# A graph attention layer on one core: a constant written by GpSimd, and the last step in halves and quarters

## The chip, the cores and the metric

The kernel runs on one core of one Trainium2 chip. The metric is the device time of the program in microseconds (us); lower is better. An execution is also recorded by the hardware profiler, and the rows below are from such a record.

## What is computed

Each of 6250 nodes has 128 features and each of 100,000 edges has 128 features; edges are sorted by their destination. After a layer norm and a relu, a graph attention layer with 4 heads of 32 features sums over the edges of each node, once the rows of the source nodes and once the projected edge features, each weighted by its own softmax.

```
h_src = (X @ W_src.T).reshape(n, H, D)
h_dst = (X @ W_dst.T).reshape(n, H, D)
e = _leaky_relu(e_src[src] + e_dst[dst])
a = _edge_softmax(e, dst, n)
h_neigh = jax.ops.segment_sum(a[:, :, None] * h_src[src], dst, num_segments=n)
e2 = _leaky_relu(e_edge + e_dst[dst])
a2 = _edge_softmax(e2, dst, n)
h_edge_agg = jax.ops.segment_sum(a2[:, :, None] * h_edge, dst, num_segments=n)
return x + h_dst + h_neigh + h_edge_agg
```

## The kernel before

**Node stage.** The first 40 us compute a table in HBM with one row of 136 numbers per node (projected features and two attention terms). GpSimd builds `ident` and the iotas, and then issues 24 gathers of raw rows of `x` (`raw_gather`, L507), for the first 24 tiles of edges, whose rows are computed on the spot instead of being fetched from the table. After them it centers six tiles of those rows (L523), waits for the table (`table_out`) and goes on with gathers from the table (L535).

**Edge stage.** Edges are cut in 49 chunks of 16 tiles of 128 edges. 100,000 edges fill 48 chunks and 1696 edges of the last one, which is 13 tiles and 32 edges of a 14th; the rest is padding. GpSimd issues one gather for each tile (14 in the last chunk), 128 rows each, 782 in all with the raw ones. `over` writes the steps out three at a time (`BUFS`), the middle ones in a hardware loop, the last four by themselves. A step is one chunk, and every engine does its part of it in a fixed order:

- VectorE, `softmax(d)`: waits for the chunk's gathers and for `he` (edge projections from ScalarE), makes the logits (L1080 to L1085), takes running maxima by scans (L1093 to L1127), and, when the weights have come back from TensorE through `wt_ps`, the messages in two halves of 8 tiles (L1153 to L1157). Between the scans it divides and finishes the output window sums of the chunk two steps earlier (`divide` L1041 to L1046, `finish` L1057 and L1059).
- TensorE: in step c it adds up the messages of chunk c-1 by one-hot matrices (`aggregate`, L678, with a carry matmul L688 at the end of each half), between them the small matmuls that the softmax of chunk c needs (L646, L652, L658, L664, L668), and then turns and projects chunk c+1 (L620, L632, L633). After the last step it adds up the last chunk's messages. A float32 matmul shows as two rows in the trace, so 8 tiles are x16.
- ScalarE: copies out of PSUM (L822, L833), the exponentials (L846, L849), and the two window sums of chunk c-1 (`window_out`, L855).
- SyncE: loads for later chunks and, in `store_windows` (L418 to L423), two stores of 128 output rows per chunk. Each reads its row number from SBUF into a register (L421) and waits until the store before it has landed, since neighbouring windows overlap.

After the last step VectorE waits for all messages, then does `divide` and `finish` for the last two chunks, 47 and 48 (counted from 0), both halves of a window pair at once; SyncE stores four windows, and the flag for unsorted input is read (L459), which ends the program.

## Time and profile before

| | us |
|---|---|
| median of 3 runs | 1031.4 (1030.11 to 1031.65) |
| the profiled execution, its own time | 1028.89 |
| its span, first to last instruction | 1027.1 |
| TensorE busy | 897.6 |
| VectorE busy | 795.6 |
| GpSimd busy | 754.6 |
| ScalarE busy | 348.0 |

The profiled execution's own time is 1.8 us above its span. Busy shares alone do not name the limit here: an engine can be called idle for a fixed piece between two instructions that nobody else causes.

### The profile page before, as it was taken

Reading aid. Unit: us, or ns where it says so; the run is one execution under the profiler, and the core shown is the slowest. Engines: PE = TensorE matmul, PEld = TensorE weight load, DVE = VectorE, ACT = ScalarE, POOL = GpSimd, SP = SyncE. Lnnn points to the kernel's source line nnn. Section 1 sums busy time; section 2 is a strip of 40 time slices with the busy share of each in tenths; the row PEclk is TensorE's granted clock in tenths of the full one; section 3 lists DMA queues with packets and bytes.
Section 4 is the critical chain, followed back from the end, with each engine's and each line's share of the span. In section 5 each row is a group of like instructions: output and inputs, shape, how many; then the busy total and the mean of one; then the engine's idle time right before and its main releaser. Section 6 shows DMA issues by size and latency. Waiting matters only on the chain.

```text
span 1027.1 us, 21883 instructions
## 1 busy us (share of the span) xinstructions
PE 897.6 (87%) x5620; PEld 750.5 (73%) x5620; DVE 795.6 (77%) x2160; ACT 348.0 (34%) x794; POOL 754.6 (73%) x796
## 2 busy tenths in 40 slices
PE   5889899999999788979988898898888888889896
PEld 4787787877778677767777776777767677777684
DVE  8787788888888677677777776777778677777875
ACT  6932342333334233323332332333233223323230
POOL 6777777777777777777777777777777777777760
PEclk9999999999999999999999999999999999899999
DMA  9879454545545445444544454454445444544420
GB/s 259 233 195 320 132 171 115 168 120 142 146 122 165 116 116 153 133 113 121 164 117 116 131 157 115 116 156 131 115 120 167 116 113 136 153 113 119 117 65 16
DMA packets 116188, 143.72 MB, mean 140 GB/s; under 512 B 39872, under 2 KB 97088, under 8 KB 109888
## 3 DMA queue, kind: packets, MB, share of 16 engines
q1 hardware_dynamic: 90704, 88.99, 27.5%
q0 software_dynamic: 25024, 54.40, 21.6%
q8 instruction: 12, 0.20, 0.1%
q14 instruction: 16, 0.13, 0.0%
q10 hardware_dynamic: 432, 0.00, 0.0%
HBM read 126.86 MB, written 16.46 MB: 140 GB/s over the span
## 4 chain that ended last, share of the span: by engine, by line
POOL 56%; issue 21%; PE 10%; DVE 8%; DMA 2%; SPq 2%; POOLq 1%; ACT 0%; DVEq 0%; ACTq 0%
POOL rows L535 53%; PE proj_ps L632 3%; PE agg_ps L678 3%; POOL rows L507 2%; SPq L414 1%; DMA base<-xn 1%; DVE msg L1157 1%; PE turn_ps L620 1%; DVE msg L1154 1%; PE agg_ps L603 1%; DMA rows<-table,idx 1%; DVE wt_ps L1126 0%; DVE run_max L1127 0%; SPq L413 0%; DVE wt_ps L1057 0%
## 5 line engine op out<-in xcount | busy, mean ns | idle before, releaser
L535 POOL DMA_INDIRECT rows<-table,idx x758 | 725.9, 958 | 231.8 <-issue 229.2
L678 PE MATMUL agg_ps<-msg,hot_memory 128*128 128x264 f32 x1568 | 414.6, 405 | 0.9 <-DVE xn L1186 0.6
L678 PEld LDWEIGHTS agg_ps<-msg,hot_memory 128*128 128x128 f32 x1568 | 292.9, 199 | 44.7 <-DVE xn L1186 0.8
L632 PE MATMUL proj_ps<-w_edge_t,xe 128*128 128x132 f32 x1568 | 271.9, 310 | 0.2 <-ACT turned L822 0.2
L632 PEld LDWEIGHTS proj_ps<-w_edge_t,xe 128*128 128x128 f32 x1568 | 240.5, 191 | 12.9 <-ACT turned L822 0.5
L822 ACT ACTIVATE turned<-turn_ps 128x512 bf16<-128x512 f32 x196 | 116.9, 597 | 360.9 <-PE turn_ps L620 359.9
L833 ACT ACTIVATE he<-proj_ps 128x432 f32<-128x432 f32 (+1 forms) x294 | 138.9, 490 | 104.7 <-PE proj_ps L633 102.0
L633 PE MATMUL proj_ps<-window,turned 128*128 128x12 bf16 x784 | 134.1, 171 | 0.0
L620 PE MATMUL turn_ps<-ident,hot_memory 128*128 128x128 f32 x784 | 126.9, 286 | 0.0
L1002 DVE TENSOR_TENSOR hot_memory<-wt_ps,rel 128x1024 f32<-128x1024 f32 x98 | 118.9, 1215 | 0.1
L1157 DVE TENSOR_TENSOR msg<-he,wt_ps 128x1024 f32<-128x1024 f32 x98 | 118.8, 1212 | 0.0
L1154 DVE TENSOR_TENSOR msg<-rows,wt_ps 128x1024 f32<-128x1024 f32 x98 | 118.5, 1209 | 0.0
L1080 DVE TENSOR_REDUCE scan_ps<-he 128x64 f32<-128x192 f32 x49 | 18.6, 379 | 117.0 <-DMA rows<-table,idx 102.8
L620 PEld LDWEIGHTS turn_ps<-ident,hot_memory 128*128 128x128 f32 x784 | 89.3, 144 | 10.2 <-issue 1.5
L855 ACT ACTIVATE agg_sb<-agg_ps 128x264 f32<-128x264 f32 x98 | 37.4, 381 | 137.5 <-PE agg_ps L688 132.6
L633 PEld LDWEIGHTS proj_ps<-window,turned 128*128 128x128 bf16 x784 | 76.7, 98 | 0.0
L646 PE MATMUL scan_ps<-ident,z 128*128 128x128 f32 x49 | 15.7, 319 | 54.4 <-DVE z L1085 54.3
L646 PEld LDWEIGHTS scan_ps<-ident,z 128*128 128x128 f32 x49 | 6.9, 141 | 69.7 <-DVE z L1085 68.5
L1153 DVE COPY msg<-wt_ps 128x64 f32<-128x64 f32 x98 | 26.3, 268 | 32.4 <-PE wt_ps L668 31.7
L664 PEld LDWEIGHTS scan_ps<-rescale_diag,ones 8*128 8x128 f32 x98 | 14.3, 182 | 43.6 <-DVE rescale_diag L1137 42.9
L664 PE MATMUL scan_ps<-rescale_diag,ones 8*128 8x8 f32 x98 | 18.8, 262 | 24.4 <-DVE rescale_diag L1137 24.3
L652 PEld LDWEIGHTS scan_ps<-ends,group_sel 128*8 128x8 f32 x98 | 4.8, 88 | 44.6 <-DVE ends L1096 44.6
(132 smaller groups left out, 852.1 us busy)
## 6 DMA issues: line engine op xcount, KB each, us to landing
xe<-edge SPq DMA_DIRECT2D x49, 1024.0 KB
rows<-table,idx POOLq DMA_INDIRECT x758
runs<-dst_runs SPq DMA_DIRECT2D x49, 192.0 KB
base_rows<-base SPq DMA_DIRECT2D x98, 64.0 KB
out<-result SPq DMA_DIRECT2D x98, 64.0 KB
table<-hot_memory SPq DMA_DIRECT2D x12, 272.0 KB
base<-xn SPq DMA_DIRECT2D x3, 1024.0 KB, 10.1
out<-xn SPq DMA_DIRECT2D x3, 1024.0 KB
```

Of the source, the lines that this page charges most:

```text
L535: g_.indirect_dma_start(out=rows[:, q, t, :], out_offset=None, in_=table[:, :], in_offset=bass.IndirectOffsetOnAxis(ap=idx[:, idx_home(c, ...
L620: last = pe.transpose(turn_ps[m % 2][:, j * P:(j + 1) * P], hot[:, q, 4 * m + j, :], ident[:, :])
L632: pe.matmul(proj_ps[n % 2][:, o:o + ROW], xe[:, q, t, :], w_edge_t[:, :], start=True, stop=True)
L633: last = pe.matmul(proj_ps[n % 2][:, o + ROW:o + HROW], turned[:, t, :], high[:, q, t // HALF, :, :].rearrange("p a h -> p (a h)"), start= ...
L664: pe.matmul(scan_ps[:, P + 4 * TILES:P + 4 * TILES + G], ones8[:, :], rescale_diag[:, :], start=True, stop=True).then_inc(S["factors_ready ...
L678: pe.matmul(agg_ps[s][:, 0:G * GC], hot[:, q, t, :], msg[:, t, :, :].rearrange("p g k -> p (g k)"), start=(t == s * HALF), stop=False)
L822: act.activation(turned[:, 4 * m:4 * m + 4, :], turn_ps[m % 2][:, :].rearrange("p (a f) -> p a f", a=4), ACT.Copy).then_inc(S["turned_out" ...
L833: act.activation(he[:, q, packs[n][0]:packs[n][-1] + 1, :], proj_ps[n % 2][:, 0:len(packs[n]) * HROW].rearrange("p (a f) -> p a f", f=HROW ...
L855: act.activation(agg_sb[:, s, :], agg_ps[s][:, 0:G * GC], ACT.Copy).then_inc(S["agg_out"], 1)
L1002: v.tensor_tensor(hot[:, q, s * HALF:(s + 1) * HALF, :], bc(steps_ps, 1, HALF), bc(rel[:, bass.ds((2 * c + s) * HALF, HALF)], 2, P), ALU.i ...
L1154: v.tensor_tensor(msg[:, a:b, 0:HEADS, 0:DH], rows[:, q, a:b, 0:P].rearrange("p t (h k) -> p t h k", k=DH), w[:, :, 0:HEADS, :].to_broadca ...
L1157: v.tensor_tensor(msg[:, a:b, HEADS:G, 0:DH], he[:, q, a:b, 0:P].rearrange("p t (h k) -> p t h k", k=DH), w[:, :, HEADS:G, :].to_broadcast ...
```

## The change

1. `carry_hot` (128x256, zeros) was a memset on VectorE, the fourth instruction there. It is now written by GpSimd as `ident` times 0, ahead of its first gather.
2. In the last chunk, only the 14 tiles with edges are turned, projected, copied, multiplied and added up (`real`, `packs_of`), and its last gather fetches 32 rows, not 128 (`edges_in`).
3. In the last step, `divide` and `finish` of chunk 46 stand ahead of the wait for the gathers. The output windows of chunks 47 and 48 are done by a new function `part`, one window at a time, with buffers of its own in SBUF (`part_rows`, `part_own`, `part_other` in the edge buffer of chunk 46). `part(47, 0)` stands between the last softmax and its messages, `part(47, 1)` behind the messages, `part(48, 0)` and `part(48, 1)` at the end. ScalarE copies the first window of chunk 47 ahead of the last exponentials.
4. The last chunk's messages are made in quarters (4, 4, 4 and 2 tiles). TensorE starts a half when its first quarter is there, and the carry is prepared between the halves.
5. SyncE reads the four last row numbers into registers ahead of time and stores each window when its `part` is done.

```
@@ -194,6 +194,10 @@
+        end_buffer = xe[:, (chunks - 3) % BUFS, :, :]
+        part_rows, part_own, part_other = (end_buffer[:, 4 * k:4 * k + 4, :] for k in range(3))
+        part_divisors = below
+
         turn_ps = [ps(f"turn_ps{i}") for i in range(2)]
@@ -256,6 +260,20 @@
             return TILES if not (isinstance(c, int) and c == chunks - 1) else -(-edges // P) - (chunks - 1) * TILES
+
+        def real(c, some):
+
+            return [t for t in some if t < gathers(c)]
+
+        def packs_of(c):
+            return [real(c, p) for p in packs if real(c, p)]
+
+        def last_one(c):
+            return isinstance(c, int) and c == chunks - 1
+
+        def edges_in(c, t):
+
+            return min(P, edges - (c * TILES + t) * P) if last_one(c) else P
@@ -452,8 +470,12 @@
             over(sp, chunks, BUFS, step)
-            store_windows(chunks - 2)
-            store_windows(chunks - 1)
+            firsts = [sp.value_load(hm_i[0:1, 0, u:u + 1], min_val=0, max_val=nodes)
+                      for u in range(2 * (chunks - 2), 2 * chunks)]
+            for k in range(4):
+                sp.wait_ge(S["part_ready"], k + 1)
+                sp.wait_ge(S["windows_out"], (2 * (chunks - 2) + k) * 16)
+                sp.dma_start(out[bass.ds(firsts[k], P), :], part_rows[:, k, :]).then_inc(S["windows_out"], 16)
             sp.wait_ge(S["windows_out"], 16 * halves)
@@ -500,6 +522,8 @@
                              pattern=[[-1, P]], channel_multiplier=1).then_inc(S["ident_done"], 1)
+            g_.wait_ge(S["ident_done"], 1)
+            g_.tensor_scalar(carry_hot[:, :, :], bc(ident[:, :], 1, 2), 0.0, None, ALU.mult).then_inc(S["consts_done"], 1)
@@ -532,8 +556,9 @@
                         g_.nop(nofuse=True)
-                    g_.indirect_dma_start(out=rows[:, q, t, :], out_offset=None, in_=table[:, :],
-                                          in_offset=bass.IndirectOffsetOnAxis(ap=idx[:, idx_home(c, q), t:t + 1], axis=0)
+                    held = edges_in(c, t)
+                    g_.indirect_dma_start(out=rows[0:held, q, t, :], out_offset=None, in_=table[:, :],
+                                          in_offset=bass.IndirectOffsetOnAxis(ap=idx[0:held, idx_home(c, q), t:t + 1], axis=0)
                                           ).then_inc(gather_sem[q], 16)
@@ -616,7 +641,7 @@
                 pe.wait_ge(S["hot_ready"], 2 * c + m // (quads // 2) + 1)
-                for j in range(4):
+                for j in range(len(real(c, range(4 * m, 4 * m + 4)))):
                     last = pe.transpose(turn_ps[m % 2][:, j * P:(j + 1) * P], hot[:, q, 4 * m + j, :], ident[:, :])
@@ -672,9 +697,14 @@
                 if t0 == 0:
-                    pe.wait_ge(S["msg_ready"], u + 1)
+                    if last_one(d):
+                        pe.wait_ge(S["quarter_ready"], s + 1)
+                    else:
+                        pe.wait_ge(S["msg_ready"], u + 1)
                     wait(pe, S["agg_out"], u - 1)
-                for t in range(s * HALF + t0, s * HALF + t1):
+                for t in real(d, range(s * HALF + t0, s * HALF + t1)):
+                    if last_one(d) and t == s * HALF + QUAD:
+                        pe.wait_ge(S["msg_ready"], u + 1)
                     pe.matmul(agg_ps[s][:, 0:G * GC], hot[:, q, t, :], msg[:, t, :, :].rearrange("p g k -> p (g k)"),
@@ -819,7 +849,8 @@
                 wait(act, S["proj_ready"], c * len(packs))
-                act.activation(turned[:, 4 * m:4 * m + 4, :], turn_ps[m % 2][:, :].rearrange("p (a f) -> p a f", a=4),
+                n = len(real(c, range(4 * m, 4 * m + 4)))
+                act.activation(turned[:, 4 * m:4 * m + n, :], turn_ps[m % 2][:, 0:n * P].rearrange("p (a f) -> p a f", a=n),
                                ACT.Copy).then_inc(S["turned_out"], 1)
@@ -851,7 +883,10 @@
                 act.wait_ge(S["agg_done"], u + 1)
-                wait(act, S["result_ready"], d)
+                if last_one(d):
+                    act.wait_ge(S["part_ready"], s + 1)
+                else:
+                    wait(act, S["result_ready"], d)
                 act.activation(agg_sb[:, s, :], agg_ps[s][:, 0:G * GC], ACT.Copy).then_inc(S["agg_out"], 1)
@@ -859,6 +894,11 @@
                     turned_copy(*after, 1)
+                if last_one(c):
+                    window_out(c - 1, 0)
+                    exps(c)
+                    window_out(c - 1, 1)
+                    return
                 exps(c)
@@ -889,7 +929,6 @@
             v.memset(eps[:, 1:2], 0.0).then_inc(S["eps_set"], 1)
-            v.memset(carry_hot[:, :, :], 0.0).then_inc(S["consts_done"], 1)
             v.memset(agg_sb[:, 1, :], 0.0).then_inc(S["consts_done"], 1)
@@ -1058,12 +1097,61 @@
+            def part(d, s):
+
+                k = 2 * (d - chunks + 2) + s
+                q = d % BUFS
+
+                def link(ins, step):
+
+                    ins.then_inc(S["part_link"], 1)
+                    v.wait_ge(S["part_link"], 4 * k + step)
+
+                v.wait_ge(S["agg_out"], 2 * d + s + 1)
+                window_sums = agg_sb[:, s, :].rearrange("p (g k) -> p g k", k=GC)
+                share = part_divisors[:, s, :]
+                link(v.tensor_scalar(share, window_sums[:, :, DH], 0.5, None, ALU.max), 1)
+                link(v.reciprocal(share, share), 2)
+                for g0, out_rows in ((0, part_own[:, k, :]), (HEADS, part_other[:, k, :])):
+                    last = v.tensor_tensor(out_rows.rearrange("p (g k) -> p g k", k=DH), window_sums[:, g0:g0 + HEADS, 0:DH],
+                                           bc(share[:, g0:g0 + HEADS], 2, DH), ALU.mult)
+                link(last, 3)
+                v.wait_ge(base_in[q], 32 * (d // BUFS + 1))
+                link(v.tensor_tensor(part_own[:, k, :], base_rows[:, q, s, :], part_own[:, k, :], ALU.add), 4)
+                v.tensor_tensor(part_rows[:, k, :], part_other[:, k, :], part_own[:, k, :], ALU.add
+                                ).then_inc(S["part_ready"], 1)
+
             links = 9
+            def messages(d, q, a, b):
+
+                w = wt_ps[:, a * G:b * G].rearrange("p (t g o) -> p t g o", g=G, o=1)
+                v.tensor_copy(msg[:, a:b, :, DH:GC], w)
+                v.tensor_tensor(msg[:, a:b, 0:HEADS, 0:DH],
+                                rows[:, q, a:b, 0:P].rearrange("p t (h k) -> p t h k", k=DH),
+                                w[:, :, 0:HEADS, :].to_broadcast([P, b - a, HEADS, DH]), ALU.mult)
+                return v.tensor_tensor(msg[:, a:b, HEADS:G, 0:DH],
+                                       he[:, q, a:b, 0:P].rearrange("p t (h k) -> p t h k", k=DH),
+                                       w[:, :, HEADS:G, :].to_broadcast([P, b - a, HEADS, DH]), ALU.mult)
+
+            def carry_on(d):
+
+                wait(v, S["agg_done"], 2 * d)
+                wait(v, S["agg_out"], 2 * d)
+                v.tensor_copy(carry_hot[:, :, 0], carry_sel[:, bass.ds(2 * d, 2)])
+                v.wait_ge(S["factors_ready"], d + 1)
+                v.tensor_tensor(carry_in[:, :, :], agg_sb[:, 1, :].rearrange("p (g k) -> p g k", k=GC),
+                                bc(scan_ps[:, P + 4 * TILES:P + 4 * TILES + G], 2, GC), ALU.mult
+                                ).then_inc(S["carried"], 1)
+
             def softmax(d, i, q):
...
                 done = [0]
-                windows_before = not (isinstance(d, int) and d < 2)
+                windows_before = not (isinstance(d, int) and d < 2) and not last_one(d)
+                if last_one(d):
+                    v.wait_ge(S["msg_ready"], 2 * d)
+                    divide(d - 2)
+                    finish(d - 2, i + (q - 2) // BUFS, (q - 2) % BUFS)
@@ -1140,6 +1228,8 @@
                     node_base(early_base[2])
+                if last_one(d):
+                    part(d - 1, 0)
                 for s in range(2):
@@ -1148,25 +1238,18 @@
                     wait(v, S["agg_done"], 2 * d - 1 + s)
-                    a, b = s * HALF, (s + 1) * HALF
-                    w = wt_ps[:, a * G:b * G].rearrange("p (t g o) -> p t g o", g=G, o=1)
-                    v.tensor_copy(msg[:, a:b, :, DH:GC], w)
-                    v.tensor_tensor(msg[:, a:b, 0:HEADS, 0:DH],
-                                    rows[:, q, a:b, 0:P].rearrange("p t (h k) -> p t h k", k=DH),
-                                    w[:, :, 0:HEADS, :].to_broadcast([P, HALF, HEADS, DH]), ALU.mult)
-                    v.tensor_tensor(msg[:, a:b, HEADS:G, 0:DH],
-                                    he[:, q, a:b, 0:P].rearrange("p t (h k) -> p t h k", k=DH),
-                                    w[:, :, HEADS:G, :].to_broadcast([P, HALF, HEADS, DH]), ALU.mult
-                                    ).then_inc(S["msg_ready"], 1)
-
-
-                wait(v, S["agg_done"], 2 * d)
-                wait(v, S["agg_out"], 2 * d)
-                v.tensor_copy(carry_hot[:, :, 0], carry_sel[:, bass.ds(2 * d, 2)])
-                v.wait_ge(S["factors_ready"], d + 1)
-                v.tensor_tensor(carry_in[:, :, :], agg_sb[:, 1, :].rearrange("p (g k) -> p g k", k=GC),
-                                bc(scan_ps[:, P + 4 * TILES:P + 4 * TILES + G], 2, GC), ALU.mult
-                                ).then_inc(S["carried"], 1)
+                    if last_one(d):
+                        messages(d, q, s * HALF, s * HALF + QUAD).then_inc(S["quarter_ready"], 1)
+                        messages(d, q, s * HALF + QUAD, min((s + 1) * HALF, gathers(d))).then_inc(S["msg_ready"], 1)
+                        if s == 0:
+                            carry_on(d)
+                    else:
+                        messages(d, q, s * HALF, (s + 1) * HALF).then_inc(S["msg_ready"], 1)
+
+                if last_one(d):
+                    part(d - 1, 1)
+                else:
+                    carry_on(d)
                 assert done[0] == links, done[0]
@@ -1196,10 +1279,8 @@
             over(v, chunks, BUFS, step)
-            v.wait_ge(S["msg_ready"], 2 * chunks)
-            for d in (chunks - 2, chunks - 1):
-                divide(d)
-                finish(d, d // BUFS, d % BUFS)
+            for s in range(2):
+                part(chunks - 1, s)
...
```

VectorE around its wait for the last gathers, before (chunk 47's carry, then chunk 48; the L1093 and L1094 rows are the first pair of scans):

```order
L1167 TENSOR_TENSOR carry_in<-agg_sb,scan_ps 128x264
L1080 TENSOR_REDUCE scan_ps<-he 128x64
L1083 TENSOR_TENSOR z<-rows,scan_ps 128x16x4
L1084 TENSOR_TENSOR z<-he,scan_ps 128x16x4
L1085 SCALAR_TENSOR_TENSOR z<-z 128x128
L1093 SCALAR_TENSOR_TENSOR wt_ps<-keep,scan_ps 128x128
L1094 SCALAR_TENSOR_TENSOR run_max<-keep,wt_ps 128x128
L1095 TENSOR_SCALAR ends<-tile_mask,wt_ps 128x16
L1096 TENSOR_SCALAR ends<-tile_mask,run_max 128x16
L1102 COPY across<-across 8x1
L1041 TENSOR_SCALAR wt_ps<-agg_sb 128x16
L1042 RECIPROCAL wt_ps<-wt_ps 128x16
```

and after (L1080 is now `divide`, L1168 the first row that needs the gathers):

```order
L1143 TENSOR_TENSOR carry_in<-agg_sb,scan_ps 128x264
L1080 TENSOR_SCALAR wt_ps<-agg_sb 128x16
L1081 RECIPROCAL wt_ps<-wt_ps 128x16
L1085 TENSOR_TENSOR wt_ps<-agg_sb,wt_ps 128x256
L1085 TENSOR_TENSOR other<-agg_sb,wt_ps 128x256
L1096 TENSOR_TENSOR wt_ps<-base_rows,wt_ps 128x256
L1098 TENSOR_TENSOR result<-other,wt_ps 128x256
L1168 TENSOR_REDUCE scan_ps<-he 128x64
```

The six rows of `divide` and `finish` moved from between the scans to ahead of the wait for the gathers.

VectorE from the last row of the last softmax to the first messages, before:

```order
L1137 TENSOR_SCALAR rescale_diag<-ident,rescale 8x8
L1153 COPY msg<-wt_ps 128x64
L1154 TENSOR_TENSOR msg<-rows,wt_ps 128x8x4x32
L1157 TENSOR_TENSOR msg<-he,wt_ps 128x8x4x32
L1153 COPY msg<-wt_ps 128x64
```

and after:

```order
L1225 TENSOR_SCALAR rescale_diag<-ident,rescale 8x8
L1113 TENSOR_SCALAR below<-agg_sb 128x8
L1114 RECIPROCAL below<-below 128x8
L1116 TENSOR_TENSOR xe<-agg_sb,below 128x128 x2
L1120 TENSOR_TENSOR xe<-base_rows,xe 128x128
L1121 TENSOR_TENSOR xe<-xe 128x128
L1129 COPY msg<-wt_ps 128x32
L1130 TENSOR_TENSOR msg<-rows,wt_ps 128x4x4x32
L1133 TENSOR_TENSOR msg<-he,wt_ps 128x4x4x32
```

The six instructions of `part(47, 0)` stand ahead of the first quarter, which is half the size of the first half.

SyncE at the end, before (the last two of the six such groups of L421 and L423):

```order
L421 TENSOR_LOAD hm_i
L421 ISA x2
L423 ISA
L423 DMA out<-result 128x128
L421 TENSOR_LOAD hm_i
L421 ISA x2
L423 ISA
L423 DMA out<-result 128x128
L459 TENSOR_LOAD any_order
```

and after:

```order
L473 TENSOR_LOAD hm_i
L473 ISA x2
L478 ISA
L478 DMA out<-xe 128x128
L478 ISA
L478 DMA out<-xe 128x128
L478 ISA
L478 DMA out<-xe 128x128
L478 ISA
L478 DMA out<-xe 128x128
L481 TENSOR_LOAD any_order
```

The reads of row numbers stand together ahead of the four stores, with none between them.

## Rows read from the trace of the kernel before

**Rows 1.** The page: busy time by engine, and the costliest group of part 5.

```profile
PE 897.6 (87%) x5620; PEld 750.5 (73%) x5620; DVE 795.6 (77%) x2160; ACT 348.0 (34%) x794; POOL 754.6 (73%) x796
...
L535 POOL DMA_INDIRECT rows<-table,idx x758 | 725.9, 958 | 231.8 <-issue 229.2
```

**Rows 2.** Timeline, start to first table gather: start, length, engine, line, idle before.

```profile
1.13 0.27 DVE L892 MEMSET carry_hot<- 128x256 f32 x1
1.24 0.28 POOL L501 TENSOR_SCALAR_AFFINE_SELECT ident<-ident 128x128 f32<-128x128 f32 x1
...
5.29 1.12 POOL L507 DMA_INDIRECT rows<-x,idx  x1 [3.77 <-DMA idx<-src_t]
...
34.45 0.95 POOL L507 DMA_INDIRECT rows<-x,idx  x1 [0.30 <-issue]
35.45 4.68 POOL L523 TENSOR_SCALAR normal<-rows,moments,spread 128x128 f32<-128x128 f32 x6
41.15 1.03 POOL L535 DMA_INDIRECT rows<-table,idx  x1 [1.02 <-DMA table<-hot_memory]
```

**Rows 3.** The chain that ended last, its first pieces: start, length, what.

```profile
1.22 3.17 DMA idx<-src_t
4.43 0.86 issue
```

**Rows 4.** Timeline: last gathers of chunks 47 and 48, VectorE's first row behind each.

```profile
979.22 0.96 POOL L535 DMA_INDIRECT rows<-table,idx  x1 [0.30 <-issue]
...
981.76 0.38 DVE L1080 TENSOR_REDUCE scan_ps<-he 128x64 f32<-128x192 f32 x1 [1.52 <-DMA rows<-table,idx]
...
996.84 0.96 POOL L535 DMA_INDIRECT rows<-table,idx  x1 [0.30 <-issue]
...
1000.00 0.38 DVE L1080 TENSOR_REDUCE scan_ps<-he 128x64 f32<-128x192 f32 x1 [4.16 <-DMA rows<-table,idx]
```

**Rows 5.** Timeline of the last step, first part.

```profile
998.51 0.71 ACT L833 ACTIVATE he<-proj_ps 128x432 f32<-128x432 f32 x2 [0.48 <-PE proj_ps L633]
...
998.67 2.03 PE L678 MATMUL agg_ps<-msg,hot_memory 128*128 128x264 f32 x8
...
1002.88 0.23 PE L652 MATMUL scan_ps<-ends,group_sel 128*8 128x32 f32 x2 [0.49 <-DVE ends L1096]
...
1004.03 0.61 PE L688 MATMUL agg_ps<-carry_in,carry_hot 128*128 128x264 f32 x2
1004.21 0.23 DVE L1108 TENSOR_TENSOR_SCAN across<-tile_keep,across,scan_ps 8x16 f32<-8x16 f32 x1
...
1004.58 0.40 PE L658 MATMUL scan_ps<-across,group_sel_t 8*128 8x32 f32 x2
...
1005.22 0.18 DVE L1121 TENSOR_TENSOR start<-scan_ps,tile_mask 128x32 f32<-128x32 f32 x1
```

**Rows 6.** Timeline of the last step, messages.

```profile
1008.12 0.27 DVE L1153 COPY msg<-wt_ps 128x64 f32<-128x64 f32 x1 [0.73 <-PE wt_ps L668]
...
1009.70 0.61 PE L688 MATMUL agg_ps<-agg_sb,carry_hot 128*128 128x264 f32 x2
...
1010.66 3.83 PE L678 MATMUL agg_ps<-msg,hot_memory 128*128 128x264 f32 x16 [0.35 <-DVE msg L1157]
```

**Rows 7.** Timeline, the last sums and the last windows.

```profile
1014.77 3.72 PE L678 MATMUL agg_ps<-msg,hot_memory 128*128 128x264 f32 x16
...
1018.97 0.39 ACT L855 ACTIVATE agg_sb<-agg_ps 128x264 f32<-128x264 f32 x1 [2.98 <-PE agg_ps L688]
1019.39 0.19 DVE L1041 TENSOR_SCALAR wt_ps<-agg_sb 128x16 f32<-128x16 f32 x1 [3.89 <-ACT agg_sb L855]
...
1021.16 0.42 DVE L1059 TENSOR_TENSOR result<-other,wt_ps 128x256 f32<-128x256 f32 x1
```

**Rows 8.** SyncE: timeline of the last two stores, and all stores by line L423.

```profile
1022.43 2.06 SPq L423 DMA_DIRECT2D out<-result  x2
...
L423 SPq DMA_DIRECT2D out<-result x98: 332/355/366, 106.6 to 1024.2; - x98
```

More of the change, by code:

```diff
@@ L629, in project @@
                     pe.wait_ge(S["parts_ready"], c + 1)
-                for j, t in enumerate(packs[n]):
+                for j, t in enumerate(real(c, packs[n])):
                     o = j * HROW
@@ L637, in front_rest @@
             def front_rest(c, i, q):
-                for n in range(len(packs)):
+                for n in range(len(packs_of(c))):
                     project(c, i, q, n)
```

11 lines of the change are left out of this document (6 added, 5 removed).

## The prediction, made before the changed kernel ran

> **What bounds the kernel now.** I read the page first. Busy times rank TensorE ahead of GpSimd, 897.6 to 754.6 us [rows 1], and would send a reader to the matmuls. But the gathers' own row says what GpSimd is idle for: 231.8 us ahead of 758 gathers, of which 229.2 us is "issue", a fixed 0.30 us between two gathers that no other engine causes. Busy and issue together are 955 us for 758 gathers, 1.26 us each. Then the timeline: the first gather starts at 5.29 us [rows 2] and the last at 996.84 [rows 4], 991.6 us for the 782 gathers; 781 periods of 1.26 us are 984, and six centering instructions (4.68 us) and a wait of 1.02 us for the table [rows 2] are nearly all of the rest. So GpSimd sets the pace from its first gather to its last, and nothing of this change touches that stretch but its start. The profile's time has three parts: 5.29 us before the first gather, 991.6 us of gathers, and a tail of 30.3 us from the start of the last gather to the end of the span (1027.1). The edit can move the first and the third. I then read the tail in the timeline, in order of time, asking at each step which of two engines came last.
>
> **1. The constant on GpSimd: 0.** VectorE loses its memset of 0.27 us at 1.13 us [rows 2]; VectorE is not what the first gather waits for, so this gives nothing. On GpSimd the multiplication comes behind L501, which ends at 1.52 us. Its length has no row; the nearest is L523, six multiplications of 128x128 with a subtraction in 4.68 us, 0.78 us each [rows 2]. For 128x256 I bound it by 0.78 and twice that, 1.56, so it ends at 2.3 to 3.1 us, plus a wait of well under 0.1 for `ident_done`. The row numbers land at 1.22 + 3.17 = 4.39 us, and GpSimd starts 0.86 us of issue later [rows 3]. The slack is 1.3 us to the landing. Behind the multiplication are queued the 24 raw gathers and then everything that GpSimd does, and a microsecond lost there is lost whole: L523, which follows the raw gathers without a gap [rows 2], feeds the table that the next gathers wait for. A gain isn't excluded either: the 0.86 us of issue and the 1.12 us of the first gather are 0.56 and 0.17 above the usual 0.30 and 0.95, and if that is a start-up of GpSimd, the multiplication could take some of it. Range -0.5 to 0; I take 0, since L523, the first two-operation arithmetic there, shows no start-up cost to be taken.
>
> The Trainium skill ("GPSIMD Engine Reference", section 2.1 Instruction dispatch) says that the first call to a freshly loaded kernel pays a load of about 6 us. No row here shows such a load, and L523 speaks against it; what it would do is the second rival.
>
> **2. The last gather and its padding: -0.8 us.** In chunk 47 VectorE's L1080 starts 981.76 - 979.22 = 2.54 us after the last gather, in chunk 48 it takes 1000.00 - 996.84 = 3.16 [rows 4]. Both wait for the gather, and the difference is that 96 of the last one's 128 rows are padding, all with row number 0. Without them I expect at most 2.54: -0.62. If making the addresses gets shorter with 32 rows (0.95 us for 128), up to 0.7 more would go. But two others come next: the gather before it, 1.26 us earlier, lands 2.54 after its own start (at 998.1), and ScalarE's last `he` copy, which ends at 999.2 [rows 5], comes only about 0.9 us earlier when TensorE skips two tiles. TensorE's L678 at 998.67 for 2.03 us [rows 5] moves with it. So the bounds are -0.6 and about -1.2; I take -0.8, near the row that is measured.
>
> The Trainium skill ("DMA: Bandwidth & Descriptors", section on the anatomy of a GpSimd DMA) says that many descriptors can be emitted before their cost shows; by that the term is -0.6 instead of -0.8, and no row here has a gather of another size.
>
> **3. `divide` and `finish` of chunk 46 ahead of the wait: -0.3 us.** They take about 2.2 us (the last pair runs from 1019.39 to 1021.58 [rows 7]) and now lie in the 4.16 us that VectorE idles before L1080 [rows 4], and still fit when the gather lands 0.8 us earlier. On the path they stood between the scans: L1108 would be free about 0.3 us after L652 (1002.88) and starts at 1004.21 [rows 5], so VectorE gains 1.0 us. TensorE takes most of that back: between L652 and L658 it has two tiles and the carry L688, which starts at 1004.03 and lasts 0.61 [rows 5]. L658 stood at 1004.58 and can't come much before 1004.5. VectorE's L1121 can follow 0.4 us later, at 1004.9, and stood at 1005.22: it was also held by `finish`. -0.3; bounds 0 and -1.0.
>
> **4. `part(47, 0)` ahead of the messages, and quarters: -0.2 us.** `part` has the six instructions of `divide` and `finish` on one window. The pair takes 2.19 us; four of the six lose 128 columns, at (0.42 - 0.18) / 224 = 1.07 ns a column (L1059 at 128x256 against L1121 at 128x32 [rows 5, 7]), so 0.54 less: 1.65 us. VectorE was idle for only 0.73 us there, from 1007.39 to 1008.12 [rows 6]. Moved by -0.3, `part` runs 1007.1 to 1008.75, so messages start 0.6 later than before. TensorE's first tile came 2.54 us after L1153 started (1010.66); a quarter has 2 x 512 + 32 columns less, 1.13 us, so 1.41: first tile at 1010.15, 0.5 us earlier than before, of which 0.3 is from step 3. The floor is TensorE itself, still busy with chunk 47's carry to about 1010.0 (1009.70 + 0.61 - 0.3) [rows 6]: quarters can't give much more wherever `part` stands. Bounds for this step +0.5 (part costs more from SBUF) and -0.35.
>
> **5. Two tiles fewer in the second half: -0.9 us.** From here TensorE is the bound: L678 at 1010.66 for 3.83 us, the carry, L678 at 1014.77 for 3.72 [rows 6, 7], 0.465 us a tile. Six tiles instead of eight: -0.93. The later quarters need 1.3 us of VectorE for 1.9 of TensorE, so they hide; so does `carry_on` between the halves.
>
> **6. The last window alone: -0.5 us.** Behind the last ScalarE copy (1018.97 [rows 7]), 2.19 us become one `part`, 1.65. `part(47, 1)` and `part(48, 0)` lie beside TensorE's second half: by my count they end at about 1017.4, and the last window's sums come at 1019.39 - 1.4 = 1018.0. The cover is 0.5 us; gone, it would cost what it lacks.
>
> **7. SyncE's stores: -2.4 us.** VectorE ends at 1021.58. The first of the last two stores starts at 1022.43, 0.85 later, the second at 1024.2, and the span ends 2.9 us behind that [rows 8], 5.5 us in all. The second waited for the first to land. Now only one store is left after the last `part`, with its row number at hand: I take 0.2 us from wait to store (bounds 0.1 and 0.85), then 2.9: 3.1 us. The store before it goes out at about 1017.6 and has to land within some 2 us; the 1.7 us between two stores says that it does. Bounds -1.7 and -2.5.
>
> **The sum:** 0 - 0.8 - 0.3 - 0.2 - 0.9 - 0.5 - 2.4 = -5.1 us. The profiled execution's own time is 1028.89, which becomes 1023.8; it lay 2.5 us below the median of the runs, so the median goes from 1031.4 to 1026.3.
>
> **Rivals.**
> - *The tail is less soft than it looks.* Step 3 gives nothing, `part` is longer and delays both the messages and the last store, the gather is no faster than 2.54: 0.6 + 0 - 0.3 (a loss) + 0.9 + 0.3 + 1.8 = 3.3 us, 1028.1. For it: two engines are within 0.5 us of each other at three places. Against it: the store, the biggest term, hangs on none of them.
> - *The multiplication has a start-up that no row shows,* and ends at, say, 8 us in place of 3. It then passes the 4.39 us at which the row numbers land by 3.6 us, all of which comes on top: 1029.9, no difference to be measured. Against it: L523's 0.78 us each. The load of 6 us that the Trainium skill's GPSIMD page names is of this size and would give about 1029.8.
> - *Slower:* the same mechanism, larger. At GpSimd's first multiplication, ahead of 782 gathers that are never behind anything else, the price is one for one. It decides at 5.1 us past the landing, that is a multiplication ending at 9.5 us, eight long; ending at 12.5 us it gives 1034.4. Nothing on GpSimd but waits is that long in the trace.
> - *The gather shrinks with its rows,* or the first gather gets the 0.5 us of start-up back: -6.3, 1025.1.
>
> **How the numbers follow.** Forecast 0.64 (1025.3 to 1027.4), less soft tail 0.17, start-up 0.06, larger start-up 0.03, the bigger gain 0.10. A difference under 0.2%, 2.1 us, can't be told from none here. The forecast, the soft tail (most of it) and the bigger gain are faster, 0.88; the start-up and a rest of the soft tail are within 0.2%, 0.08; 0.04 slower. The range goes from 1025.1, less 1.0 for medians that wander (the three runs span 1.5 us), to the soft tail's 1028.1 plus the same: 1024.1 to 1029.1.
>
> **What would show it.** The first gather at 5.3 us, the last still 991.6 us behind it; L1168 (the former L1080) about 2.3 to 2.5 us after the last gather's start, with `divide` and `finish` ahead of it in the same idle time; TensorE's first tile of chunk 48 right behind chunk 47's carry; 12 matmul rows in the second half; four stores at about 1008, 1015, 1017 and 1020 in the old frame, and 3.1 us from VectorE's end to the span's. I am wrong if the first gather moves, if the gathers' period isn't 1.26 us, or if the last store still waits for the one before it.

## The result, and the profile after

| | us |
|---|---|
| median of 4 runs, after | 1016.69 (1015.93 to 1017.88) |
| median of 4 runs, before | 1031.04 (1030.11 to 1031.65) |
| ratio, with its 95% interval | 0.9867 (0.9852 to 0.9881) |
| the profiled execution after, its own time and its span | 1016.27, 1014.4 |

The kernel is 14.3 us faster, where 5.1 was forecast; the time lies below the range. The page of the changed kernel, the rows that answer to [rows 1]:

```profile
PE 894.2 (88%) x5608; PEld 748.5 (74%) x5608; DVE 796.4 (79%) x2177; ACT 347.5 (34%) x793; POOL 747.4 (74%) x797
...
L560 POOL DMA_INDIRECT rows<-table,idx x758 | 717.7, 947 | 232.0 <-issue 229.8
```

758 gathers are busy for 717.7 us in place of 725.9. Their idle time is the same 0.30 us each; it is the gather itself that went from 958 ns to 947 in the mean. The timeline of the changed kernel, to set beside [rows 2]: start, length, engine, line.

```profile
1.61 0.87 POOL L526 TENSOR_SCALAR carry_hot<-ident 128x256 f32<-128x256 f32 x1
5.35 1.17 POOL L531 DMA_INDIRECT rows<-x,idx  x1 [2.86 <-DMA idx<-src_t]
...
34.55 0.94 POOL L531 DMA_INDIRECT rows<-x,idx  x1 [0.30 <-issue]
35.53 4.76 POOL L547 TENSOR_SCALAR normal<-rows,moments,spread 128x128 f32<-128x128 f32 x6
41.30 1.03 POOL L560 DMA_INDIRECT rows<-table,idx  x1 [1.01 <-DMA table<-hot_memory]
...
989.18 0.88 POOL L560 DMA_INDIRECT rows<-table,idx  x1 [0.30 <-issue]
```

The multiplication takes 0.87 us and is over 2.9 us before the first gather, which starts 0.06 later than before. From the first gather to the last it is 983.8 us, where it was 991.6; from the last gather to the end of the span (1014.4) it is 25.2, where it was 30.3. So of the span's 12.7 us, 7.7 are in the stretch that the prediction took for untouched, and 5.0 in the tail. The medians differ by 14.3, since the profiled execution of the kernel before, at 1028.89, lies 2.2 us under its median and the one of the changed kernel only 0.4. In the second profile of the kernel before (c1 below, 1030.98) the same stretch takes 993.6 us, 9.8 more than in the changed kernel. The tail's rows, which answer to [rows 4 to 8]:

```profile
990.67 1.08 ACT L865 ACTIVATE he<-proj_ps 128x432 f32<-128x432 f32 x2 [0.48 <-PE proj_ps L658]
990.91 0.42 DVE L1098 TENSOR_TENSOR result<-other,wt_ps 128x256 f32<-128x256 f32 x1
...
991.86 0.38 DVE L1168 TENSOR_REDUCE scan_ps<-he 128x64 f32<-128x192 f32 x1 [0.53 <-ACT he L865]
...
995.88 0.61 PE L718 MATMUL agg_ps<-carry_in,carry_hot 128*128 128x264 f32 x2
996.42 0.40 PE L683 MATMUL scan_ps<-across,group_sel_t 8*128 8x32 f32 x2
...
996.86 0.19 DVE L1209 TENSOR_TENSOR start<-scan_ps,tile_mask 128x32 f32<-128x32 f32 x1 [1.48 <-PE scan_ps L683]
...
1000.44 0.21 DVE L1129 COPY msg<-wt_ps 128x32 f32<-128x32 f32 x1
...
1001.35 0.61 PE L718 MATMUL agg_ps<-agg_sb,carry_hot 128*128 128x264 f32 x2
1001.87 3.83 PE L708 MATMUL agg_ps<-msg,hot_memory 128*128 128x264 f32 x16
...
1005.98 2.83 PE L708 MATMUL agg_ps<-msg,hot_memory 128*128 128x264 f32 x12
...
1009.30 0.39 ACT L890 ACTIVATE agg_sb<-agg_ps 128x264 f32<-128x264 f32 x1 [2.72 <-PE agg_ps L718]
1009.72 0.17 DVE L1113 TENSOR_SCALAR below<-agg_sb 128x8 f32<-128x8 f32 x1 [1.17 <-ACT agg_sb L890]
...
1011.01 0.29 DVE L1121 TENSOR_TENSOR xe<-xe 128x128 f32<-128x128 f32 x1
```

SyncE's four stores, from its rows by line:

```profile
L478 SPq DMA_DIRECT2D out<-xe x4: 332/332/333, 1000.7 to 1011.5; - x4
```

The last starts 0.2 us behind VectorE's last row and the span ends 2.9 us later.

### The profile page after: what moved, and what is told of

It is laid out like the page before. It is cut to its first block, busy times and chain, and to the rows that moved or that the text cites. A ratio compares the mean times of both kernels' runs of the same rounds, so it can differ in the third digit from the quotient of the medians.

```text
span 1014.4 us, 21888 instructions
## 1 busy us (share of the span) xinstructions
PE 894.2 (88%) x5608; PEld 748.5 (74%) x5608; DVE 796.4 (79%) x2177; ACT 347.5 (34%) x793; POOL 747.4 (74%) x797
## 4 chain that ended last, share of the span: by engine, by line
POOL 50%; issue 19%; PE 16%; DVE 9%; SPq 2%; DMA 1%; ACT 1%; POOLq 0%; DVEq 0%; ACTq 0%
POOL rows L560 48%; PE proj_ps L657 6%; PE agg_ps L708 6%; POOL rows L531 2%; PE turn_ps L645 1%; SPq L432 1%; SPq L431 1%; PE agg_ps L718 1%; DVE msg L1133 1%; DVE msg L1130 1%; DVE wt_ps L1214 1%; DVE run_max L1215 1%; PE agg_ps L628 1%; DVE wt_ps L1181 1%; DVE run_max L1182 1%
## 5 line engine op out<-in xcount | busy, mean ns | idle before, releaser
L560 POOL DMA_INDIRECT rows<-table,idx x758 | 717.7, 947 | 232.0 <-issue 229.8
L708 PE MATMUL agg_ps<-msg,hot_memory 128*128 128x264 f32 x1564 | 412.9, 404 | 0.6 <-DVE xn L1269 0.6
L708 PEld LDWEIGHTS agg_ps<-msg,hot_memory 128*128 128x128 f32 x1564 | 291.5, 199 | 43.7 <-DVE xn L1269 0.8
L1133 DVE TENSOR_TENSOR msg<-he,wt_ps 128x1024 f32<-128x1024 f32 (+1 forms) x100 | 118.8, 1188 | 0.0
L1130 DVE TENSOR_TENSOR msg<-rows,wt_ps 128x1024 f32<-128x1024 f32 (+1 forms) x100 | 118.5, 1185 | 0.0
L1168 DVE TENSOR_REDUCE scan_ps<-he 128x64 f32<-128x192 f32 x49 | 18.6, 379 | 107.3 <-DMA rows<-table,idx 87.8
L1129 DVE COPY msg<-wt_ps 128x64 f32<-128x64 f32 (+1 forms) x100 | 26.5, 265 | 30.9 <-PE wt_ps L693 30.3
## 6 DMA issues: line engine op xcount, KB each, us to landing
base<-xn SPq DMA_DIRECT2D x3, 1024.0 KB, 10.6
```

Of the source, the lines that this page charges most:

```text
L560: g_.indirect_dma_start(out=rows[0:held, q, t, :], out_offset=None, in_=table[:, :], in_offset=bass.IndirectOffsetOnAxis(ap=idx[0:held, id ...
L708: pe.matmul(agg_ps[s][:, 0:G * GC], hot[:, q, t, :], msg[:, t, :, :].rearrange("p g k -> p (g k)"), start=(t == s * HALF), stop=False)
L1130: v.tensor_tensor(msg[:, a:b, 0:HEADS, 0:DH], rows[:, q, a:b, 0:P].rearrange("p t (h k) -> p t h k", k=DH), w[:, :, 0:HEADS, :].to_broadca ...
L1133: return v.tensor_tensor(msg[:, a:b, HEADS:G, 0:DH], he[:, q, a:b, 0:P].rearrange("p t (h k) -> p t h k", k=DH), w[:, :, HEADS:G, :].to_br ...
```

## The experiments

A kernel with one time has been run once; single times of one kernel differ by up to 3.2 us (the six runs of d1 go from 1026.59 to 1029.77), so in those the lengths of the gathers carry the argument, not the time. They are far steadier: in each of the 20 profiles the median is the same in every hundred of the table gathers.

In all of them the length of a gather is read by line. The numbers behind the colon are the shortest, the median and the longest of them in ns, then the starts of the first and the last one. The kernel before, in a second profile (c1 below), raw gathers and table gathers:

```profile
L507 POOL DMA_INDIRECT rows<-x,idx x24: 951/955/1119, 5.3 to 34.8; - x24
L535 POOL DMA_INDIRECT rows<-table,idx x758: 949/955/2252, 41.5 to 998.9; - x190
```

and the changed kernel:

```profile
L531 POOL DMA_INDIRECT rows<-x,idx x24: 940/944/1174, 5.3 to 34.5; - x24
L560 POOL DMA_INDIRECT rows<-table,idx x758: 875/944/2265, 41.3 to 989.2; - x190
```

A tensor-scalar operation is an instruction that combines each element of one tile with a number, or with one number per partition: the multiplication by 0 is one, and so is each centering instruction. The centering always stands between the 24 raw gathers and the table gathers. Of all kernels, medians in ns; "early" is ahead of the first gather; the tail is from the start of the last gather in the program (in e2 the added one) to the end of the span; us is the median of the runs or the one time, with the kernel before on the same chip behind it:

| kernel | tensor-scalar operation outside the centering | centering | last gather | raw | table | tail | us (before) |
|---|---|---|---|---|---|---|---|
| before, c1 | none | GpSimd | 128 rows | 955 | 955 | 30.3 | 1030.98 (1030.72) |
| after | early | GpSimd | 32 | 944 | 944 | 25.2 | 1016.69 (1031.04) |
| a1 | none | GpSimd | 32 | 944 | 952 | 24.9 | 1021.85 (1030.14) |
| a2 | early | GpSimd | 128 | 944 | 944 | 30.5 | 1022.04 (1030.14) |
| a3 | none, memset early | GpSimd | 32 | 944 | 952 | 24.8 | 1021.08 (1030.14) |
| a4 | behind gather 1 | GpSimd | 32 | 944 | 944 | 25.2 | 1016.50 (1030.14) |
| b1 | none | GpSimd | 128 | 955 | 955 | 30.2 | 1030.73 (1030.40) |
| b2 | behind gather 24 | GpSimd | 32 | 947 | 955 | 24.7 | 1025.12 (1030.40) |
| b3 | none | elsewhere | 32 | 944 | 944 | 26.8 | 1016.83 (1030.40) |
| b4 | early, 128x1 | GpSimd | 32 | 944 | 944 | 25.6 | 1017.51 (1030.40) |
| c2 | none, tensor-tensor early | GpSimd | 32 | 944 | 952 | 24.8 | 1020.53 (1030.72) |
| c3 | none | elsewhere | 128 | 944 | 944 | 30.3 | 1020.17 (1030.72) |
| c4 | none | GpSimd | 32 | 944 | 952 | 26.2 | 1024.53 (1030.72) |
| d1 | none | GpSimd | 32 | 944 | 952 | 29.6 | 1026.99 (1030.45) |
| d2 | none | GpSimd | 128 | 955 | 955 | 25.7 | 1025.43 (1030.45) |
| d3 | behind gather 12 | GpSimd | 32 | 944 | 944 | 25.2 | 1016.27 (1030.45) |
| d4 | early | GpSimd | 32 | 944 | 944 | 26.5 | 1018.58 (1030.45) |
| e1 | none | GpSimd | 128, one of 32 mid-way | 958 | 956 | 31.0 | 1032.58 (1031.40) |
| e2 | none | GpSimd | one of 32 behind it | 944 | 952 | 29.0 | 1026.91 (1031.40) |

### Each half of the change alone (a1, a2)

```
a1, from the changed kernel:
-            g_.wait_ge(S["ident_done"], 1)
-            g_.tensor_scalar(carry_hot[:, :, :], bc(ident[:, :], 1, 2), 0.0, None, ALU.mult).then_inc(S["consts_done"], 1)
+            v.memset(carry_hot[:, :, :], 0.0).then_inc(S["consts_done"], 1)
a2, from the kernel before: the same lines with + and - exchanged
```

> The changed kernel with part 1 undone: carry_hot is again a memset on VectorE and GpSimd has no multiplication ahead of its first gather. Theory (the multiplication ahead of the first gather shortens every gather): gathers of 955 ns as before, a tail of 25.2 us from the last gather's start, about 5 us under before. Rival (something in the other parts, the program's length or the short last gather, shortens them): gathers of 944 ns and about 14 us under before.

> The kernel before with part 1 alone. Theory: gathers of 944 ns, 781 periods shorter by 11 ns, so about 8 us under before, with the old tail of 30.3 us. Rival (the other parts do it): gathers of 955 ns and no change.

The ratio to before is 0.9918 (0.9902 to 0.9935) for a1, 8.3 us, and 0.9919 (0.9902 to 0.9936) for a2, 8.1 us. a2 is as expected: the multiplication alone makes the gathers 944 ns, and the tail stays as it was, 30.5 us.

```profile
L509 POOL DMA_INDIRECT rows<-x,idx x24: 940/944/1163, 5.3 to 34.3; - x24
L537 POOL DMA_INDIRECT rows<-table,idx x758: 940/944/2262, 41.0 to 989.7; - x190
```

a1 has the tail that was expected, but not the gathers: 8.3 us where its tail gives 5.3, and its gathers change length in mid-run, from 944 to 952:

```profile
L529 POOL DMA_INDIRECT rows<-x,idx x24: 940/944/1133, 5.3 to 34.4; - x24
L558 POOL DMA_INDIRECT rows<-table,idx x758: 875/952/2262, 41.2 to 995.2; - x190
```

Between the two rows lie only the six centering instructions and a wait. So two causes were at work, and the other half of the change held one of them. The two halves add up to 16.4 us and the whole change gives 14.3: both shorten some of the same gathers, by 2.5 us in all (24 by 11 ns, 758 by 3), and that can be had only once.

### What kind of operation, and where (a3, a4, b2, b4, c2, d3)

```
a3: g_.memset(carry_hot[:, :, :], 0.0) in place of the multiplication
a4, b2, d3: the multiplication behind the 1st, the 24th, the 12th raw gather
b4: g_.tensor_scalar(spare[:, :], ident[:, 0:1], 0.0, None, ALU.mult), carry_hot by VectorE
c2: g_.tensor_tensor(spare[:, :], ident[:, 0:1], ident[:, 1:2], ALU.mult), carry_hot by VectorE
```

> The changed kernel with a memset of carry_hot on GpSimd, behind the same wait, instead of the multiplication. Theory (the kind of operation counts: a kind that GpSimd has not run yet must come ahead of the first gather): gathers of 955 ns, about 8 us over the changed kernel. Rival (any further instruction or a later place in the instruction stream does it): 944 ns, no change from the changed kernel.

> The changed kernel with the multiplication one place later, behind the first raw gather and ahead of the other 781. Theory (what counts is which kind GpSimd runs first, the multiplication or the gather): 955 ns for all gathers. Rival (a state that the multiplication leaves and that any later gather finds): 944 ns from the second gather on.

> The changed kernel with the multiplication behind all 24 raw gathers and just ahead of the six centering instructions. Theory C (the first arithmetic on GpSimd after many gathers costs every later one 8 ns, unless the first was this multiplication by a constant): 944 ns throughout, as in the changed kernel. Theory D (it has to come within the first gathers): 952 ns from the table on, 6 us over the changed kernel.

> The changed kernel with the multiplication on one column of a scratch tile (128x1) in place of the 128x256 constant, which VectorE writes again. Theory C (what matters is that the operation ran, not what it wrote or how long): 944 ns throughout, and the time of the changed kernel. Rival (its 0.87 us, that is where it ends, matters): 952 ns from the table on.

> The changed kernel with another kind of GpSimd arithmetic ahead of the first gather: a product of two columns of ident (a tensor-tensor operation, 128x1) in place of the tensor-scalar one; VectorE writes carry_hot again. Theory C1 (the later centering's own kind must have run first): 944 ns for the raw gathers and 952 from the table on, as in the kernels without the multiplication, 6 us over the changed kernel. Rival (any arithmetic with an input ahead of the gathers does it): 944 ns throughout, 1016 to 1018 us.

> The changed kernel with the multiplication behind the twelfth raw gather. Behind the first it still gave 944 ns throughout, behind the 24th 955 from the table on. If the number of gathers ahead of it matters little: 944 throughout, 1016 to 1018 us. If it has to come within the first few: 952 or 955 from the table on, 1022 to 1025 us.

All six kernels have the new tail, so a1 is what they are compared with. A memset or a product of two tensors changes nothing against a1: 944 ns for the raw gathers, 952 from the centering on. The same tensor-scalar operation on one column, 0.25 us long, does all that the full one does. b4 and c2 differ only in that one small operation, its kind and with it its second input, and in both VectorE still writes `carry_hot`, so the memset that VectorE lost isn't the cause. My first theory, that the multiplication must be ahead of the first gather, fell with a4: behind the first or the twelfth gather is as good. Behind the 24th, directly ahead of the centering, it isn't (b2): the raw gathers are 947 and those behind 955, again 8 more.

```profile
L529 POOL DMA_INDIRECT rows<-x,idx x24: 943/947/1142, 5.3 to 34.3; - x24
L560 POOL DMA_INDIRECT rows<-table,idx x758: 878/955/2257, 41.8 to 998.5; - x190
```

In the kernels whose last gather has 32 rows, then, the first tensor-scalar operation of an execution costs the later gathers 8 ns if 24 gathers have run before it, and nothing if 0, 1 or 12 have. It is not a rule for all of them: where the last gather has 128 rows (before, c1, b1, d2), the first such operation comes behind 24 gathers too, and the length is 955 ns on both sides of it.

### Without the centering on GpSimd (b3, c3)

```
c3, from before, and b3, from a1:
-                shares = {"v": (0,), "a": (1,), "g": (2, 3)}
+                shares = {"v": (0, 1), "a": (2, 3), "g": ()}
```

> The changed kernel without the multiplication and with the six centering instructions given to VectorE and ScalarE, so that GpSimd has no arithmetic by a tensor-scalar operation at all. Theory C: nothing switches the gathers, 944 ns throughout. Rival (the switch comes from the other form of gather, rows of the table in place of rows of x): 952 ns from the table on.

> The kernel before with the six centering instructions on VectorE and ScalarE, so that GpSimd does no tensor-scalar arithmetic. Its raw gathers were 955 ns before the first centering ran, so the centering can't have made those long. Theory C alone: raw gathers 955 ns, and what follows stays at 955. Rival (the long raw gathers belong to the program's later content, which this edit takes out): 944 ns throughout, about 8 us under before plus what the missing 4.7 us of centering gives, 1020 us.

With no tensor-scalar operation on GpSimd at all, nothing switches: 944 ns throughout, in the new kernel (b3) and in the old one (c3).

```profile
L507 POOL DMA_INDIRECT rows<-x,idx x24: 940/944/1110, 5.3 to 34.3; - x24
L535 POOL DMA_INDIRECT rows<-table,idx x758: 940/944/2265, 40.8 to 988.0; - x190
```

c3 is 10.6 us under before by this one line. Most of it is 782 gathers by 11 ns (8.6 us). And it contradicts the simple form of my theory: the raw gathers run ahead of the centering, and still they were 955 ns with it and are 944 without it.

b3's last gather starts 1.0 us earlier than that of the changed kernel, and yet its tail is 1.6 us longer, 26.8 us. VectorE's first row behind the gather waits there for ScalarE's `he` copy, as it does in the changed kernel:

```profile
988.20 0.88 POOL L558 DMA_INDIRECT rows<-table,idx  x1 [0.30 <-issue]
...
992.47 0.38 DVE L1167 TENSOR_REDUCE scan_ps<-he 128x64 f32<-128x192 f32 x1 [0.52 <-ACT he L863]
```

With gathers of 944 ns and the new tail, GpSimd no longer sets the pace of the last step alone: b3's gain of 1.0 us in the gathers didn't reach the end. Why the copy was not earlier too stays open.

### What the end of the program does to its start (b1, c1, d1, d2, e1, e2)

```
b1: part_link, part_ready and quarter_ready declared in the kernel before, unused
c1: the kernel before, unchanged
d1, from before:  out=rows[0:held, q, t, :], idx[0:held, ...], held = 32 in the last gather, else P
d2, from a1:      held = P always
e1, e2, from before: one more gather, of 32 rows into an unused tile, behind the centering (e1), behind the last gather (e2)
```

> The kernel before with the three further semaphores of the change declared and not used, which moves the numbers of the semaphores that the gathers raise. The runs so far show three lengths of a gather: 955 ns (before, throughout), 944 ns (with the multiplication, throughout) and, in the two kernels with the new tail and no multiplication, 944 ns for the raw gathers and 952 ns from the table on. Theory A (semaphore numbers set the 955): raw gathers 944 and table gathers 952 here too, about 2.5 us under before. Theory B (something else in the longer program does): 955 throughout, no change.

> The kernel before once more, unchanged, for the length of its gathers. If the length belongs to the program: 955 ns, raw and table, again. If it is drawn anew in each execution: one of the other lengths seen (944, 947, 952 ns).

> The kernel before with one edit: the last gather fetches 32 rows, not 128. Theory E (the form of this last gather is what makes all gathers of the kernel before 955 ns): 944 ns raw and 952 from the table on, as in a1_tail_only, so 2.5 us, plus 0.5 in the tail (L1080 2.6 instead of 3.16 us after the last gather's start): 1027.5. Rival (the new tail's other edits do it): 955 ns throughout, 0.5 us under before.

> a1_tail_only with the last gather at 128 rows again, so that GpSimd's program is that of the kernel before. Theory E: 955 ns throughout, and 3.16 us from the last gather's start to VectorE's first row behind it, so 3.2 us over a1_tail_only. Rival: 944 raw and 952 from the table on, 0.6 us over a1_tail_only.

> The kernel before with one further gather, of 32 rows into an unused tile, behind the six centering instructions and ahead of the first table gather; the last gather has 128 rows. Theory F (a short gather resets a state of GpSimd where it runs, the centering sets it, and it lives on into the next execution): the table gathers, behind the reset, are 944 or 947 ns, and the raw ones of the next execution too, since nothing sets the state behind the reset; 1.0 us for the further gather, 8 us less in all, about 1023. Theory G (fixed by the program's content: a short gather anywhere gives 944 raw and 952 from the table on): 952 ns from the table on, 1029.

> The kernel before with the same further gather of 32 rows behind the last one, where nobody waits for it. Theories F and G both: 944 ns raw and 952 from the table on, as in d1_short_last_gather, 2.5 us under before. If instead the shorter work of the last gather itself mattered: 955 throughout, no change.

The lengths belong to the program: c1 repeats before, and c4 (below) repeats a1, to the nanosecond in the medians. Semaphore numbers are not it (b1). The form of the last gather is (d1, d2): with 32 rows in it, all 24 raw gathers of the execution, 960 us earlier, are 944 ns and the table's 952; with 128 rows, 955 and 955. d1, whose only edit this is, has a ratio of 0.9967 (0.9954 to 0.9981), 3.5 us: 0.7 in the tail, and 2.5 by the shorter gathers (24 by 11 ns and 758 by 3); the remaining 0.3 is within the interval.

```profile
L507 POOL DMA_INDIRECT rows<-x,idx x24: 940/944/1133, 5.3 to 34.3; - x24
L536 POOL DMA_INDIRECT rows<-table,idx x758: 875/952/2257, 41.1 to 995.4; - x190
```

A short gather behind a last one of 128 rows does the same (e2), so it is not the missing padding. The last gather that VectorE needs starts in e2 1.25 us ahead of the added one, 30.3 us before the end, so the tail itself is the old one. The same short gather in the middle does not, and both my theories of it fell there (e1):

```profile
L509 POOL DMA_INDIRECT rows<-x,idx x24: 952/958/1119, 5.3 to 34.6; - x24
L530 POOL DMA_INDIRECT spare_rows<-table,idx x1: 949/949/949, 41.4 to 41.4; - x1
L540 POOL DMA_INDIRECT rows<-table,idx x758: 951/956/2254, 42.7 to 999.8; - x190
```

The last gather is not all that acts on the start, either. a2 and c3 end with 128 rows and have raw gathers of 944 ns: an early multiplication, or no tensor-scalar operation at all, does it too. b2 ends with 32 rows and has 947.

That something at the end of a program changes its first gathers would fit a state that GpSimd keeps from one execution to the next, though not the form of it that I tested in e1, where a short gather resets it on the spot. It would also fit something fixed when the program is loaded. No run tells the two apart. That the multiplication shortens the gathers is shown (a2, and b4 against c2); how it does so stays open.

### The tail's terms (c4, d4)

```
c4, from a1: messages(d, q, s * HALF, min((s + 1) * HALF, gathers(d))) in one piece, TensorE waits for it
d4, from the changed kernel:
-                sp.wait_ge(S["part_ready"], k + 1)
+                sp.wait_ge(S["part_ready"], k // 2 * 2 + 2)
```

> The changed kernel without the multiplication (as a1_tail_only) and with the last chunk's messages by halves (8 and 6 tiles) again. By the prediction's step 4, TensorE's first tile of chunk 48 comes 1.1 us later than with quarters, the rest follows, and the tail from the last gather's start to the end is 26.3 us in place of 25.2. Rival (TensorE's work on chunk 47 sets that start, so quarters gave nothing): 25.2 to 25.5. For the gathers: 944 ns raw and 952 from the table on if the lengths belong to the program, since GpSimd's program is that of a1_tail_only.

> The changed kernel with SyncE waiting for both windows of a chunk before it stores either. By the prediction's step 7 the last store then waits for the landing of the one before it, which starts only when the last window is done: 1.7 us more in the tail, 26.9 in place of 25.2. Rival (the gain lay in the row numbers read ahead, not in the landing): under 0.3 us more.

Without quarters, TensorE's first tile of chunk 48 comes 2.53 us behind the first message row, not 1.44 (a1), and the tail is 26.2, not 24.9; 0.2 of these 1.3 us are the last gather's. TensorE now idles for it (in the changed kernel L708 at 1001.87 has no idle time before it):

```profile
1010.20 3.16 PE L701 MATMUL agg_ps<-msg,hot_memory 128*128 128x264 f32 x13 [1.01 <-DVE msg L1127]
```

With stores by pairs, VectorE's end is followed by 4.77 us in place of 3.10: 1.7 more, the landing of one store, as forecast. The distance from the last gather to VectorE's first row behind it happened to be 0.3 shorter in this profile (2.33 for 2.68), so the tail is 1.3 longer.

```profile
L478 SPq DMA_DIRECT2D out<-xe x4: 332/332/332, 1007.9 to 1013.8; - x4
```

## Why the prediction was wrong, by its steps

**What bounds the kernel** was right: one gather after another on GpSimd. The sentence drawn from it, that "nothing of this change touches that stretch but its start", was the error, and step 1 of the sum (the constant on GpSimd: 0, with -0.5 to 0 around it) is the step that failed. I bounded what the multiplication could cost or give where it stands, and never what it could do to the 782 instructions behind it, at 11 ns each. It did neither harm nor good at the start (first gather at 5.35 for 5.29) and the gathers took 7.7 us less. 11 ns by 781 periods are 8.6; in this pair of profiles 0.8 went to one gather at 50.48 us that lasted 2.27 us, where it had been 1.50, but the next one gave about half of that back, and such single gathers differ from profile to profile (2.25 us in c1). The prediction's list of signs had the right item, a period that isn't 1.26 us (it was 1.25); but none of the rivals used it, and the range had no room for it.

**Step 2** (the last gather, -0.8): wrong by a part of its own. Its 32 rows were priced as tail only, and they too act on all gathers (d1). With the padded gather and no multiplication (d2) the gathers are 955 ns again and the tail is 4.6 us shorter than before; the forecast without step 2 is 4.3. That is the change as the prediction saw it. In the tail step 2 gave 0.48. L1168 starts 2.68 us behind the last gather and waits for ScalarE's `he` copy, the limit that was named but not priced right. With slower gathers the copy has more time, VectorE waits for the gather itself, and the same distance is 2.42 (a1) and 2.29 (a3); there the term is -0.7 to -0.9, as forecast. Making the addresses of 32 rows took 0.88 us for 0.94, so 96 rows are 0.07 us and not up to 0.7. The Trainium skill ("DMA: Bandwidth & Descriptors", section on the anatomy of a GpSimd DMA) says that many descriptors can be emitted before their cost shows. The trace agrees: 0.07 us for 96 rows.

**Steps 3 to 7**, each with its forecast behind it, from the distances between the rows above and those of before:

| | measured | forecast |
|---|---|---|
| 3. L1168 to L1209 | -0.2 | -0.3 |
| 4. L1209 to TensorE's first tile of chunk 48 | -0.4 | -0.2 |
| 5. to the last ScalarE copy | -0.9 | -0.9 |
| 6. from there to VectorE's end | -0.6 | -0.5 |
| 7. from there to the span's end | -2.4 | -2.4 |

In step 3 VectorE now idles for 1.48 us until L683, which TensorE reaches behind its carry: the gain of 1.0 us was taken back by TensorE as worked out. In step 4 the `part` takes 1.57 us, for 1.65. Step 4's floor was named, and it is reached: TensorE's carry L718 starts at 1001.35 and the first tile follows it at 1001.87. The gain is 0.1 above the bound of 0.35, since the floor was set by the carry's whole row of 0.61 us and the tile starts 0.52 behind the carry's start. Step 7's mechanism is shown by d4, the quarters' worth by c4.

The tail's sum, -5.0 for -5.1, is closer than its terms deserve: 0.3 too much in step 2 and 0.1 in step 3 were made up by steps 4 and 6. That is luck.

**The rivals.** The soft tail didn't happen, nor did the bigger gain: the first gather got nothing back. The multiplication has no start-up: it takes 0.87 us for 128x256. The Trainium skill ("GPSIMD Engine Reference", section 2.1 Instruction dispatch) names a load of about 6 us at the first call to a freshly loaded kernel. The trace doesn't show it for this operation, which starts at 1.61 us and has ended by 2.48. The real effect of the multiplication had the other sign, and none of the rivals had its form: an effect of one instruction on the length of all others of another kind.

## What to carry to other kernels

Where one instruction is issued hundreds of times and nothing hides it, its own length is a term of the sum: 1% of it was worth 8 us, more than the 5 us of the whole reworked end of this kernel. An edit that adds, moves or removes another kind of instruction on that engine, or changes the form of one of its calls, can change that length, so measure it by its median before and after, and keep such an edit apart from the rest. At the end of a kernel, look for stores that wait for each other's landing, and for the place where the second engine takes back what the first gained.

## What the runs showed that was not expected

- The median length of GpSimd's gather of 128 rows is 944, 947, 952 or 955 ns (956 and 958 in e1), the same over hundreds of calls and in repeated programs. Single gathers scatter by a few ns around it (mostly 940 to 947 in the changed kernel).
- In kernels whose last gather has 32 rows, the first tensor-scalar operation of an execution lengthens every later gather by 8 ns if 24 gathers ran before it, and by nothing if 0, 1 or 12 did (0: 256 columns or one). Memsets, iotas, and a tensor-tensor operation ahead of the gathers don't replace it. In kernels that end with 128 rows, with the centering in place and no early operation, all gathers are 955 ns (956 to 958 in e1), ahead of the centering and behind it; with an early one (a2) all are 944.
- With the centering in place and no early tensor-scalar operation, a gather of 32 rows as the last one of the program makes the first 24, 960 us earlier, 944 ns instead of 955. The same gather mid-way doesn't.
- A gather of 32 rows keeps GpSimd busy for 0.875 us, one of 128 rows for 0.944, in kernels with short gathers. The 0.949 us of the one in e1 is no exception: it is the first gather behind the wait for the table, and there one of 128 rows takes 1.03 us, about 0.08 more than the others.
